# Attention step with the next unit's transposes ahead of the value products, ScalarE's copy ahead of its exponential, and VectorE's output work half by half

## The edit

In each step of attention TensorE now issues the next unit's transposes (and the own keys' transpose) before the value products of the current unit. ScalarE copies the transposed probabilities of unit u+1 before it takes the exponential of unit u+2. In the output layer VectorE finishes multiply and subtraction of the first half before it starts the second.

```diff
@@ attention, TensorE
                     if exists(b, h + 2):
                         score(*at(b, s, h + 2))
-                    weigh(b, s, h)
-                    if h % 2 == 1:
-                        weigh_own(b, s, h // 2)
                     if exists(b, h + 1):
                         turn(b + (h + 1) // HK, (h + 1) % HK)
                     if h % 2 == 0:
                         turn_own(b, h // 2)
+                    weigh(b, s, h)
+                    if h % 2 == 1:
+                        weigh_own(b, s, h // 2)
@@ attention, ScalarE
                 for h in range(HK):
+                    if exists(b, h + 1):
+                        keep_cached(b + (h + 1) // HK, (h + 1) % HK)
                     if exists(b, h + 2):
                         exp(*at(b, s, h + 2))
-                    if exists(b, h + 1):
-                        keep_cached(b + (h + 1) // HK, (h + 1) % HK)
@@ output_layer, VectorE, low_parts
                         dve.wait_ge(loaded[half], t * 32 + 32)
                         nc.vector.tensor_tensor(o[:, half, :, :, :], o[:, half, :, :, :], inv[:, half, :, :, :],
                                                 ALU.mult).then_inc(scaled, 1)
-                    for half in range(2):
                         dve.wait_ge(high, t * 2 + (half + 1))
                         dve.wait_ge(done, t * 2 + (half + 1))
                         nc.vector.tensor_tensor(
```

## The program it belongs to

```python
x = x + _L0_cond_ref(x, L0_cond_weight, itok_B_1_14)        # adapter product
x = x + _L1_cond_ref(x, itok_B_0_7, ...)                    # expert LoRA, top 2 of 8
x = x + _L2_cond_ref(x, L2_cond_weight, itok_B_3_7)         # adapter product
x = x + _L3_cond_ref(x, ..., itok_Bx16_0_63, itok_B_207_1644)

# inside _L3: D, HQ, HK = 128, 32, 8; L = 16 pages * 32 = 512 cached keys
q, k = _rope(_rmsnorm(q, q_norm_w), pos), _rope(_rmsnorm(k, k_norm_w), pos)
kc = k_cache[block_table].reshape(bsz, L, HK, D)
vc = v_cache[block_table].reshape(bsz, L, HK, D)
k_all, v_all = concat([kc, k], axis=1), concat([vc, v], axis=1)
scores = einsum('bqhd,bkhd->bhqk', q, repeat(k_all, 4)) * SCALE
scores = where(valid, scores, -1e+30)
o = einsum('bhqk,bkhd->bqhd', softmax(scores), repeat(v_all, 4))
return einsum('bse,de->bsd', o.reshape(bsz, seqlen, HQ * D), Wo)
```

## Where the time went without the edit

| | |
|---|---|
| time, median of 3 runs | 3004.78 us (3001.21 to 3010.51) |
| time of the profiled execution | 2993.32 us |
| its span | 2991.6 us |
| mean granted TensorE clock | 0.956 of full speed |
| TensorE matmul busy | 2724.7 us, 91% |
| VectorE busy | 1493.2 us, 50% |
| ScalarE busy | 1454.2 us, 49% |
| value products, first to last start | 1162.4 to 2530.6 us |
| ScalarE copy at_PT (L1323) | 512 times, mean 574 ns |
| accumulator read after an exponential | 0.19 us |
| transposes of a unit (L1174) | 0.60 us for the four |
| VectorE masking at_scores (L1257) | 512 times, mean 724 ns |
| output matmuls (L1498), clock from 2700 to 2980 us | 0.96 |

### Its profile

How to read it: one execution, slowest core, us unless ns; L and a number is a source line. 1 busy time by engine, 2 the same in 40 slices (tenths; PEclk the granted TensorE clock), 3 DMA queues, 4 the chain that set the end, 5 groups by cost and what they waited for, 6 DMA issues and landing times. The chain is left out here.

```text
span 2991.6 us, 58368 instructions
## 1 busy us (share of the span) xinstructions
PE 2724.7 (91%) x16400; PEld 2198.7 (73%) x16400; DVE 1493.2 (50%) x3170; ACT 1454.2 (49%) x3919; POOL 786.1 (26%) x1073
## 2 busy tenths in 40 slices
PE   5768587999999986999999999999999998599998
PEld 4334325888888875888888888888888887477777
DVE  3632376787877504444444444444444444434343
ACT  2730295666666424565656555555555554211111
POOL 0100013666666402232323232323232321000000
PEclk8988798999999998999999999999999999799999
DMA  6422432333332335454545454545454543655553
GB/s 225 130 60 84 143 99 81 96 106 95 105 96 92 113 136 190 155 178 153 178 153 178 153 179 153 179 153 179 153 179 153 179 153 118 217 190 190 189 189 133
DMA packets 271580, 439.84 MB, mean 147 GB/s; under 512 B 26237, under 2 KB 141693, under 8 KB 271494
## 3 DMA queue, kind: packets, MB, share of 16 engines
q1 hardware_dynamic: 234630, 304.61, 30.2%
q0 software_dynamic: 36864, 134.23, 13.5%
HBM read 337.84 MB, written 100.93 MB: 147 GB/s over the span
## 5 line engine op out<-in xcount | busy, mean ns | idle before, releaser
L1192 PEld LDWEIGHTS at_psO<-at_PT,at_V 128*128 128x128 f32 x4096 | 496.4, 191 | 178.3 <-ACT at_PT L1323 134.4
L1314 ACT ACTIVATE at_probs<-at_scores,at_least 128x544 f32<-128x544 f32 x512 | 383.4, 749 | 483.7 <-DVE at_least L1257 482.9
L1257 DVE CUSTOM_DVE_ANT_0 at_scores<-at_psS,at_mask 128x544 f32<-128x544 f32 x512 | 370.6, 724 | 447.5 <-PE at_psS L1163 444.2
L1192 PE MATMUL at_psO<-at_PT,at_V 128*128 128x128 f32 x4096 | 583.0, 285 | 9.0 <-DMA at_V<-in_L_cond_v_cache,at_rows_slot 4.6
L1163 PE MATMUL at_psS<-at_K,at_Q 128*128 128x256 f32 (+1 forms) x2048 | 555.6, 394 | 15.6 <-POOL at_K L1058 15.6
L960 POOL TENSOR_TENSOR pr_m<-pr_u,crossed 128x256 f32<-128x256 f32 x320 | 355.6, 1131 | 211.4 <-DVE pr_u L913 211.4
L1163 PEld LDWEIGHTS at_psS<-at_K,at_Q 128*128 128x128 f32 x2048 | 350.3, 191 | 42.6 <-issue 15.8
L1323 ACT COPY at_PT<-at_psP 128x512 f32<-128x512 f32 x512 | 293.9, 574 | 49.7 <-PE at_psP L1174 38.2
L812 PE MATMUL pr_ps<-pr_WH,XH 128*128 128x512 f32 x768 | 316.4, 412 | 0.0
L1174 PE MATMUL at_psP<-ident,at_probs 128*128 128x128 f32 x2048 | 307.8, 273 | 0.5 <-ACT at_probs L1314 0.5
L812 PE MATMUL pr_ps<-pr_WH,XL 128*128 128x512 f32 x768 | 303.4, 395 | 0.0
(11 more groups left out here) (157 smaller groups left out, 3834.1 us busy)
## 6 DMA issues: line engine op xcount, KB each, us to landing
qT<-pr_turned_out SPq DMA_DIRECT2D x128, 256.0 KB, 2.3
at_Q<-qT SPq DMA_DIRECT2D x64, 512.0 KB, 3.3
oT<-at_out SPq DMA_DIRECT2D x64, 512.0 KB, 6.4
ol_o<-oT SPq DMA_DIRECT2D x32, 1024.0 KB, 8.5
ol_inv<-inverse SPq DMA_DIRECT2D x32, 1024.0 KB, 10.3
l0w_nat<-in_L_cond_weight SPq DMA_DIRECT2D x16, 1024.0 KB, 5.5
at_K<-kT_own SPq DMA_DIRECT2D x128, 128.0 KB, 3.1
x<-l_y_row SPq DMA_DIRECT2D x48, 256.0 KB, 2.0
```

What stands on the lines that cost most here:

```text
L1192: last = nc.tensor.matmul(psO[:, q, h % QUAD, :], V[:, s, n, h * DH:(h + 1) * DH], PT[:, h % 2, n, :], start=h % QUAD == 0 and n == 0, sto ...
L1257: nc.vector.tensor_tensor_reduce(out=scores[:, h % 2, :], in0=psS[:, h % 2, FROM:FROM + KEYS], in1=mask[:, s, first:first + KEYS], scale=- ...
L1314: nc.scalar.activation(probs[:, h * KEYS:(h + 1) * KEYS], scores[:, h % 2, :], ACT.Exp, bias=least[:, h % 2:h % 2 + 1], scale=-1.0, accum_ ...
```

## Timing with the edit

New time over old: 0.9696, so faster.

The changed kernel takes 2913.7 us (median of 4, 2910.5 to 2917.9) against 3004.9 before, a ratio of 0.9696 with a 95% interval of 0.9674 to 0.9717: 91 us or 3.0% faster. The forecast was 2958 us in a range of 2934 to 2990; the direction was right, the gain was nearly twice the size. The profiled execution took 2916.4 us with a span of 2914.6 us.

What follows compares the result with a forecast made beforehand. TensorE was taken to set the pace in attention, with 512 units of 2.67 us in about 1368 us. The sum was 3004.8 - 48 (attention) + 1 = 2958 us, range 2934 to 2990.

Steps and rivals of the forecast that it cites:

- The cause of the gain: Attention, TensorE: the value products' wait for ScalarE's copy at_PT (134.4 us of 178.3 us idle) goes.
- the size of the wait: Attention, scores to value products: mean gap 1.03 us against 0.92, so 0.11 us saved per unit, times 512 = 56 us.
- the deduction: Attention: 48 us taken instead of 56, as some batch boundaries will still wait.
- The step on new limits: Attention: copy, exponential, transposes and handovers make 2.26 us, fitting in about 2.57; exponential ready about 0.4 us before its transposes.
- the term of nothing: Output stage: about 24.3 us per tile against 24.2 before, counted as 0, with plus 8 us as bad case.
- 2.2: Output stage, VectorE: first subtraction about 2.2 us sooner, no longer behind the second multiply.

## Review

### Why the forecast had the right sign and half the size

**The cause of the gain, which was forecast.** The kernel became 91 us faster mainly because TensorE no longer waits in attention for ScalarE's copy of the transposed probabilities. Attention's part of the change alone gave 77 us (ratio 0.9742, 0.9712 to 0.9772), and the stretch from the first to the last value product shrank from 1368.2 to 1291.6 us. Most of it is when the copy comes. With the copy moved ahead of the exponential and TensorE's order untouched the kernel was 59 us faster. With TensorE's order changed and ScalarE's untouched it was not faster at all (ratio 1.0004), as the same 179 us of idle time moved from the value products' weight loads to the transposes', whose single PSUM buffer the same late copy empties. Once the copy comes in time, TensorE's order is worth something too: with both, it adds 20.7 us on top of ScalarE's (1312.3 to 1291.6 us).

**The step that failed: the size of the wait.** The forecast took the mean of two distances from scores to value products (0.92 and 1.14 us), called 0.92 the distance without a wait, and multiplied the 0.11 us between that mean and 0.92 by 512. That made 56 us, and 48 after a deduction for waits at batch boundaries. The stage gained 75.3 us. Two parts of this step were off, in opposite directions, and the deduction was not needed:

- The loss before the group was smaller. Over some 340 units the mean distance was 0.985 us before and 0.919 after: 0.066 us, times 512 = 34 us and not 56. Two units were too few.
- The loss inside the group was left out. A group of eight value products took 0.974 us before and 0.893 after: 0.081 us, times 512 = 41 us. The sum of 75 us is the measured 75.3. The trace before had a sign of it: the two value product groups that the forecast read were 1.12 and 1.16 us long, and such a group is 1.06 us long after.
- Nothing was left to deduct. Of the idle time before the value products' loads 4.4 us are left, one wait for a load of values, which was there before too.

The loss inside goes with the first weight load. When the copy is in time, that load starts ahead of its matmul, under the group before: 0.11 us ahead after the change. When it is late, the load starts with the end of the wait: before the change load and matmul both started at 2005.85, after 0.51 us without a load, and one of the eight matmuls is longer. The third duration (of min, median and max, in ns) shows it. First before, in that group:

```profile
L1192 PE MATMUL at_psO<-at_PT,at_V x8: 275/275/377, 2005.9 to 2006.7; 128*128 128x128 f32 x8
```

Then after:

```profile
L1192 PE MATMUL at_psO<-at_PT,at_V x8: 275/275/275, 2003.3 to 2004.0; 128*128 128x128 f32 x8
```

One matmul record of eight has 377 ns instead of 275: 0.10 us more. The ends of matmuls are modelled, so the price of 0.081 us a group is taken from the starts. The trace with ScalarE's order alone shows the same within one kernel: 0.97 us for a group whose load started 0.03 us ahead of its matmul, 0.90 us for one whose load started 0.19 us ahead.

The page "TensorE: Matmul & The Clock Gate" of the Trainium skill, section "Step-by-step: what each phase is for", says that TensorE pulls weight loads ahead of matmuls in flight when their row groups do not conflict or the load goes to the background buffer, while the matmuls themselves stay in program order; the traces agree, as after the change the value products' load starts 0.11 us before its matmul (2003.15 and 2003.26). The page "Perfetto Trace Analysis" of the Trainium skill, section "Tensor Engine Instruction (MATMUL, LD_WEIGHTS)", says that the profiler estimates a matmul's end. No run here shows that by itself; the traces fit it, as eight matmuls of 275 ns each take only 0.893 us from the first one's start to the next group's.

**The step on new limits, which was right.** The forecast held that copy, exponential, transposes and handovers fit in a unit of 2.57 us with a slim margin. They do: a unit now takes 2.53 us, and of the idle time before the transposes' loads only 2.4 us end with the exponential. It was to be ready 0.4 us before its transposes; in two neighbouring units it was done 0.11 and 0.46 us before their first load. With TensorE's order alone changed the limit shows: the distance from scores to transposes was 0.92 and 1.19 us in turn, so in every second unit the copy came 0.27 us too late.

**The output stage, where the forecast said no gain.** The forecast held that a tile would take as long as before, since the next loads still go out behind the add and the second half now runs in series. It counted nothing (1 us of loss in its sum). The time of a tile was about right: from add to add, the last distance of 17.6 and 17.4 us left out, it took a mean of 24.5 us before (22.4 to 27.0, short and long mostly in turn) and 24.3 us after (23.2 to 25.8). What set it changed. Before, the chain that ended last went through TensorE's output matmuls (11% of the span, 3% after). After the change it runs through the loads and VectorE, as forecast:

```profile
2728.66 8.19 DMA ol_inv<-inverse
2736.88 2.31 DVE ol_o L1463
2743.35 2.30 DVE ol_o L1463
2745.67 1.92 ACT ol_OH L1455
2752.44 7.77 DMA ol_inv<-inverse
```

Yet the output's order alone made the kernel 17 us faster (ratio 0.9944, 0.9926 to 0.9962; 11 us by the medians, 2999.9 to 2989.2 us), so the term of nothing was wrong. The traces support a part: from the last value product to the last output matmul the four kernels with the old order in the output layer (attention's part alone, the kernel before, ScalarE's order alone, TensorE's order alone) took 455.4, 456.8, 458.8 and 460.0 us. The two with the new order (the output's order alone, the whole change) took 448.4 us each. What makes it up is not settled. The first subtraction of a tile comes 3.3 us sooner after its multiply (7.55 to 4.27 us), where the forecast had 2.2. But on top of attention's part, with only the first tile in the new order (456.2 us) or only the later ones (456.7 us) the stretch lay among those of the old order, one trace each. And these two kernels took as little time as the whole change (2915.2 and 2913.1 us against 2913.7). The granted clock in the stage rose from 0.95 to 0.98 with the even pace, but in the kernel with only the later tiles changed it rose as much and its stretch from the first to the last output matmul was only 0.4 us shorter (387.0 against 387.4). What the gain beyond the traced 7 to 8 us is, and whether it is more than spread, stays open.

The sum: 77 us from attention where 48 were forecast, and 10 to 17 us from the output stage where none was, of which the traces show 7 to 8. Together that covers the 91 us.

### What to carry to other kernels

Put the operation that the pacing engine waits for first on its engine's queue, ahead of work that is itself still waiting for input; reordering the pacing engine alone can merely move the same idle time to the next user of the same buffer. Price a wait on TensorE by the distances between group starts over some hundred units, and take the waiting group's own length into the sum: a late operand also exposes the group's first weight load. Where two engines' orders are changed together, run each alone before crediting either.

### What was not expected of the hardware

- Idle time before a weight load is not lost time one for one. 178.3 us before the value products' loads went to 4.4, 80.9 us stand before the transposes' loads with next to nothing that releases them, and the stage is 75.3 us shorter.
- A lateness of some 0.1 us decides. With ScalarE's order alone, units in which one more transpose of 0.11 us stands ahead of the scores have no loss in the group (0.891 us on average), the others lose 0.06 us (0.949 us).
- In the output stage TensorE's granted clock was 0.95 when the pace alternated between some 22.5 and 26 us a tile, and 0.97 to 0.98 when it was more even, between 23.2 and 25.8 us, with the same work.
